# Layer 0 into attention 1: gating a cycle sooner, query heads in the last cycle, the last batch's chain between the first items, and the mask in tiles

### What is the reference?

```python
# layer 0
x = x + attn0(cond0(x))            # x W_adapter^T; 32 heads of 16, causal, rotary
x = x + ffn0(lora0(x))             # adapter down and up; router scores of 64 experts,
                                   # softmax over the top 16, z * gate, then B_w
# layer 1, first half
y    = masked mean of x over the first length[b] features
gate = sigmoid(conv1d(y, 5 taps))  # one value per token
h    = x * gate
q, k, v = h @ w_qkv                # 32 query heads, 8 key and value heads of 128
p    = softmax(q k^T * scale - slope * sqrt(distance), causal)
x    = x + (p v) @ w_o
# layer 1, second half: paged attention and quantised MLP, unchanged
```

### What does the change do?

The gating of x by ACT, with its split into high and low parts, starts in the middle of the second to last layer 0 cycle instead of at its end. The first four query heads are laid in the last cycle. The rest of batch 7's output, router and expert chain is laid between attention items 0 to 3, in one function for each engine, and heads 4 to 7 behind it. Heads 8 and on move one item later. The low parts of the first group's attention weights go from DVE to POOL. The mask is written by 16 products of 32 by 32 identity tiles for each half of a batch's heads, each with 512 columns, instead of four 128 by 128 ones; the mask itself is stored once per quarter and broadcast over four heads. The diff, cut to its core; DVE's order follows that of PE:

```diff
-    put("causal", np.where(p[None, :] <= p[:, None], 0.0, NEG))
+    put("quarter", p[:, None] % 32 + 32 * np.arange(4)[None, :])
...
-        causalb = area(17984, GH * P // 2).bitcast(BF16)
+        causalb = area(17984, GH * P // 2).bitcast(BF16).rearrange("p (c n) -> p c n", c=4)
...
@@ -385,9 +388,16 @@
                             pe.wait_ge(s_prec, 2)
                         else:
                             pe.wait_ge(s_tm, b)
+                    else:
+                        pe.wait_ge(a1_qc, 3)
+                        pe.wait_ge(s_tm, b)
                     pe.wait_ge(s_pr, QUADS * b + 4)
-                for r in range(4):
-                    pe.matmul(bank(r), identb[:], causalb, start=True, stop=True, skip_group_check=True)
+                for c in range(4):
+                    for r in range(4):
+                        rows = slice(32 * r, 32 * r + 32)
+                        pe.matmul(heads(PS[32 * c:32 * c + 32, r, :], 4), identb[rows, rows],
+                                  causalb[rows, c, :].unsqueeze(1).broadcast_to([32, 4, P]),
+                                  start=True, stop=True, skip_group_check=True)
                 for t in range(2):
                     for r in range(4):
                         mm = pe.matmul(bank(r, 2 * P, t * 2 * P), qT0[32 * r:32 * r + 32, b % 2, 2 * u + t, :],
...
+                    turn_gated(2)
                 probs_transposes(b, 7)
                 if b + 2 < B:
                     y_product(b + 2, (3,))
                 weighted(b, 1)
+                if b + 2 == B:
+                    turn_gated(3)
 
             def last_cycle(b):
                 scores(b, 0)
-                out_product(b - 1, 7)
-                turn_gated(1)
+                project_q_head(0)
+                out_product(b - 1)
                 probs_transposes(b, 0)
                 probs_transposes(b, 1)
-                x_transposes(b - 1, 7)
+                x_transposes(b - 1)
+                project_q_head(1, (0, 1, 2))
+                conv_and_down(b - 1)
+                project_q_head(1, (3,))
                 probs_transposes(b, 2)
-                conv_and_down(b - 1, 7)
+                router_scores(b - 1)
+                project_q_head(2, (0, 1))
                 probs_transposes(b, 3)
+                project_q_head(2, (2, 3))
+                z_product(b - 1)
                 scores(b, 1)
-                pe.wait_ge(a1_xl, 2)
+                zg_transposes(b - 1)
                 weighted(b, 0)
-                router_scores(b - 1, 7)
-                turn_gated(2)
-                turn_gated(3)
-                z_product(b - 1)
-                zg_transposes(b - 1)
                 ffn_out(b - 1)
                 probs_transposes(b, 4)
                 probs_transposes(b, 5)
-                project_q_head(0)
+                project_q_head(3)
                 probs_transposes(b, 6)
                 probs_transposes(b, 7)
+                turn_gated(4)
+                conv_alone(b - 1)
                 weighted(b, 1)
+
+            def first_items(b):
+                project_kv1(0)
+                out_product(b, 7)
+                turn_k1(0)
+                turn_gated(5)
+                scores1(0)
+                x_transposes(b, 7)
+                project_kv1(1)
+                conv_and_down(b, 7)
+                turn_gated(6)
+                router_scores(b, 7)
+                turn_k1(1)
+                turn_probs1(0)
+                scores1(1)
+                weigh1(0)
+                project_kv1(2)
+                z_product(b, 1)
+                turn_k1(2)
+                project_out1(0)
+                turn_probs1(1)
+                scores1(2)
+                zg_transposes(b, 1)
+                weigh1(1)
+                project_kv1(3)
+                project_out1(1)
+                turn_k1(3)
+                turn_probs1(2)
+                scores1(3)
+                ffn_out(b)
+                weigh1(2)
+                project_kv1(4)
+                conv_alone(b)
+                project_out1(2)
+                turn_k1(4)
+                turn_probs1(3)
+                turn_gated(7)
+                weigh1(3)
+                project_kv1(5)
+                for n in range(GH, 2 * GH):
+                    project_q_head(n)
 
             y_product(0)
             project_q(0)
...
@@ -588,26 +652,9 @@
             for b in range(B - 1):
                 cycle(b)
             last_cycle(B - 1)
-            turn_gated(4)
-            project_kv1(0)
-            out_product(B - 1)
-            turn_k1(0)
-            project_q_head(1, (0, 1))
-            x_transposes(B - 1)
-            project_q_head(1, (2, 3))
-            conv_and_down(B - 1)
-            turn_gated(5)
-            project_q_head(2, (0, 1))
-            router_scores(B - 1)
-            z_product(B - 1, 5)
-            project_q_head(2, (2, 3))
-            turn_gated(6)
-            project_q_head(3, (0, 1))
-            zg_transposes(B - 1, 5)
-            project_q_head(3, (2, 3))
-            return ffn_out, last_conv
-
-        def dve_layer0(dve, lo_of_gated, lo_of_weights1, lo_of_out_weights1, lo_of_v1):
+            first_items(B - 1)
+
+        def dve_layer0(dve, lo_of_gated, lo_of_weights1, lo_of_v1, softmax_max1, normalise1, lo_of_probs1, lo_of_o1, add1):
             ch = Chain(dve, s_dve0)
 
             def lo_of_weight0(w, k):
...
-                                  ALU.mult).then_inc(s_msk, 1)
+                for c in range(4):
+                    mask = dve.tensor_scalar(causalb[:, c, :], cst["iota"][:, 0:P], cst["quarter"][:, c:c + 1], -NEG,
+                                             ALU.is_gt, ALU.mult)
+                mask.then_inc(s_msk, 1)
                 ch.link(dve.tensor_reduce(parity, cst["hmask"].rearrange("p (h e) -> p e h", e=2), AX, ALU.add))
                 dve.tensor_scalar(parity, parity, -float(HD0) ** -0.5, None, ALU.mult).then_inc(s_msk, 1)
                 dve.tensor_copy(identb[:], ident).then_inc(s_msk, 1)
...
+                lo_of_o1(2)
+                gate_alone(b)
+                lo_of_v1(4)
+                normalise1(3)
+                gate_ready(b)
+                add1(2)
+                lo_of_probs1(3)
+                lo_of_o1(3)
+                lo_of_gated(7)
+                for part in range(GH):
+                    lo_of_weights1(1, part)
...
-                exps(b, 1)
-                hi_of_gated(1)
-                exps(b, 2)
-                exps(b, 3)
+                for j in range(4):
+                    exps(b, j)
                 probT_copy(b, 0)
                 probT_copy(b, 1)
-                xT_copy(b - 1, 7)
+                q_head_copy(0)
+                xT_copy(b - 1)
+                gate(4)
+                hi_of_weights1(0, GH)
                 probT_copy(b, 2)
                 probT_copy(b, 3)
-                gate(2)
-                gate(3)
-                exps(b, 4)
+                q_head_copy(1)
                 gate_exp(b - 2)
+                q_head_copy(2)
                 router_exp(b - 1)
-                exps(b, 5)
-                hi_of_gated(2)
-                hi_of_gated(3)
                 zgT_copy(b - 1)
-                exps(b, 6)
-                probT_copy(b, 4)
-                exps(b, 7)
+                for j in range(4, QUADS):
+                    exps(b, j)
+                    if j == 6:
+                        probT_copy(b, 4)
                 probT_copy(b, 5)
-                gate(4)
+                q_head_copy(3)
                 probT_copy(b, 6)
                 probT_copy(b, 7)
-                q_head_copy(0)
-                hi_of_weights1(0, GH)
+                hi_of_gated(4)
+                gate_exp(b - 1)
+                gate(5)
+
...
+                hi_of_o1(0)
+                exps1(1)
+                kv_copies1(2)
+                kT_copy1(2)
+                hi_of_probs1(1)
+                zgT_copy(b, 1)
+                hi_of_o1(1)
...
             dve.tensor_scalar(pos[:], clen[:], cst["token"], None, ALU.add).then_inc(s_row0, 1)
 
         def pool_tables(pool):
+            def lo_of_weights1(part):
+                pool.wait_ge(a1_wh, part + 1)
+                a, b = (part * P, part * P + P) if part < GH else (GH * HD, QKV)
+                pool.tensor_tensor(w_qkv[1][:, :, a:b], stage_qkv[:, :, a:b], w_qkv[0][:, :, a:b],
+                                   ALU.subtract).then_inc(a1_wl, 1)
+
+            def lo_of_out_weights1(h):
+                pool.wait_ge(a1_woh, h + 1)
+                pool.tensor_tensor(w_out[1][:, h, :], stage_out[:, h, :], w_out[0][:, h, :],
+                                   ALU.subtract).then_inc(a1_wol, 1)
 
             hh = HD // 2
             ch = Chain(pool, s_chp)
@@ -1076,6 +1208,11 @@
                 if w:
                     ch.link(pool.tensor_scalar(angle[:, w, :], angle[:, w, :], float(np.pi / 2), None, ALU.add))
```

(245 more changed lines are left out.)

77 lines of the change are left out of this document (22 added, 55 removed).

### What does the profiler show before the change?

How to read it: one execution, slowest core, us unless ns; L and a number is a source line. 1 busy time by engine, 2 the same in 40 slices (tenths; PEclk the granted TensorE clock), 3 DMA queues, 4 the chain that set the end, 5 groups by cost and what they waited for, 6 DMA issues and landing times.

```text
span 2127.6 us, 35433 instructions
## 1 busy us (share of the span) xinstructions
PE 2030.9 (95%) x12241; PEld 1714.6 (81%) x12264; DVE 1538.7 (72%) x3387; ACT 1333.8 (63%) x3810; POOL 812.6 (38%) x803
## 2 busy tenths in 40 slices
PE   6999977999999999989999999999999999999985
PEld 5777755888888888868888888888888888888863
DVE  5566753566566555557788888887878888888887
ACT  3566662455455445446677776777767767777785
POOL 4100001400000000005666666666666666666773
PEclk9999998999999999989999999999999999999997
DMA  8011101011011001101111121111111111112000
GB/s 295 26 51 46 51 1 69 5 56 65 31 35 65 30 26 50 55 13 67 31 60 52 32 82 31 62 51 33 61 50 46 67 32 62 51 31 82 28 31 30
DMA packets 45009, 108.65 MB, mean 51 GB/s; under 512 B 15634, under 2 KB 21010, under 8 KB 40354
## 3 DMA queue, kind: packets, MB, share of 16 engines
q1 hardware_dynamic: 28450, 72.80, 9.8%
q0 software_dynamic: 16384, 33.59, 5.2%
HBM read 103.20 MB, written 3.15 MB: 50 GB/s over the span
## 4 chain that ended last, share of the span: by engine, by line
PE 86%; DVE 8%; ACT 4%; issue 1%; DMA 0%; POOLq 0%; POOL 0%; SPq 0%; DVEq 0%; ACTq 0%
PE PS L1510 10%; PE PS L1414 8%; PE PS L1522 8%; PE PS L1276 8%; PE PS L1336 7%; PE PS L1477 7%; PE PS L1495 6%; PE PS L1428 4%; PE PS L1289 4%; PE PS L1480 3%; PE PS L344 3%; PE PS L1304 3%; PE PS L1321 2%; PE PS L488 2%; PE PS L334 2%
## 5 line engine op out<-in xcount | busy, mean ns | idle before, releaser
L2342 POOL DMA_INDIRECT kcache<-in_kcache,rows x256 | 250.9, 980 | 564.1 <-DVE x_res L1655 493.4
L2350 POOL DMA_INDIRECT vcache<-in_vcache,rows x256 | 257.5, 1006 | 139.9 <-PE PS L1304 64.2
L1816 DVE CUSTOM_DVE_ANT_0 pr<-PS,ffn_weights,sm 128x640 f32<-128x640 f32 x256 | 225.4, 885 | 96.4 <-PE PS L1480 96.4
L2195 ACT ACTIVATE pr<-pr,sm 128x640 f32<-128x640 f32 x256 | 212.5, 830 | 36.8 <-DVE sm L1816 36.1
L1832 DVE TENSOR_TENSOR prT_lo<-PS,prT_hi 128x512 fp32r<-128x512 f32 x320 | 209.0, 686 | 34.3 <-ACT prT_hi L2206 28.6
L2206 ACT ACTIVATE prT_hi<-PS 128x512 fp32r<-128x512 f32 x320 | 178.2, 597 | 60.8 <-PE PS L1495 60.3
L1495 PE MATMUL PS<-consts,pr 128*128 128x128 f32 x1280 | 172.9, 273 | 3.1 <-DVE prT_lo L1832 2.1
L1495 PEld LDWEIGHTS PS<-consts,pr 128*128 128x128 f32 x1280 | 149.8, 141 | 28.1 <-DVE prT_lo L1832 3.6
L2356 POOL TENSOR_TENSOR vcached_lo<-vcache,vcached_hi 128x512 fp32r<-128x512 f32 x64 | 83.3, 1301 | 223.7 <-ACT vcached_hi L2178 223.7
L2058 ACT ACTIVATE pr<-pr,sm 128x128 f32<-128x128 f32 x256 | 99.7, 391 | 105.6 <-DVE sm L1645 105.6
L1477 PE MATMUL PS<-kT_lo,qT_hi 128*128 128x320 f32 x512 | 154.1, 309 | 0.0
(11 more groups left out here) (322 smaller groups left out, 6359.3 us busy)
## 6 DMA issues: line engine op xcount, KB each, us to landing
arena<-in_wqkv SPq DMA_DIRECT2D x16, 1536.0 KB, 6.4
arena<-in_wo SPq DMA_DIRECT2D x16, 1024.0 KB, 5.4
arena<-in_wcT SPq DMA_DIRECT2D x8, 1024.0 KB, 5.7
kcache<-in_kcache,rows POOLq DMA_INDIRECT x256
vcache<-in_vcache,rows POOLq DMA_INDIRECT x256
arena<-in_xT SPq DMA_DIRECT2D x8, 256.0 KB, 6.2
x_res<-in_x SPq DMA_DIRECT2D x1, 2048.0 KB, 14.8
ffn_weights<-in_alibi SPq DMA_DIRECT2D x2, 1024.0 KB, 5.9
```

What stands on the lines that cost most here:

```text
L1816: dve.tensor_tensor_reduce(pr2[:, h, :].rearrange("p (a n) -> p a n", a=2), PS[:, SCORE_BANK[h]:SCORE_BANK[h] + 2, 0:HALF], keymask[:, b, ...
L2195: act.activation(pr2[:, h, :], pr2[:, h, :], ACT.Exp, bias=nm2[:, h:h + 1], scale=-1.0, accum_out=rs2[:, h:h + 1]).then_inc(a2_ex, 1)
L2342: pool.indirect_dma_start(out=kcache[:, c, :], out_offset=None, in_=T["kcache"], in_offset=bass.IndirectOffsetOnAxis(ap=rows[:, g, b, c:c ...
L2350: pool.indirect_dma_start(out=vcache[:, c, :], out_offset=None, in_=T["vcache"], in_offset=bass.IndirectOffsetOnAxis(ap=rows[:, g, b, c:c ...
```

### How fast was the old version?

| quantity | before |
|---|---|
| time, median of 3 runs | 2124.57 us (2123.82 to 2127.34) |
| profiled execution | 2129.42 us, span 2127.6 us |
| TensorE (PE) busy | 2030.9 us, 95% of the span |
| VectorE (DVE) busy | 1538.7 us, 72% |
| ScalarE (ACT) busy | 1333.8 us, 63% |
| GpSimd (POOL) busy | 812.6 us, 38% |
| PE share of the chain that ended last | 86% |
| granted clock of the run | 0.979 |

### What happened to the run time?

The edit saved 1.7% of the run time.

The changed kernel takes 2089.28 us (median of 4 runs, 2087.98 to 2092.57) beside 2125.60 us for the kernel before on the same chip: a ratio of 0.9832, with a 95% interval from 0.9814 to 0.9849. It is faster by 36.3 us. The profiled execution took 2088.90 us with a span of 2087.1 us, 40.5 us less than the profiled span before.

What follows compares the result with a forecast made beforehand. The prediction took the kernel to be bound by TensorE. Waits (18 us), clock (6 us) and mask (2 us) sum to 26 us off 2124.6 us, so it forecast 2099 us, with a range from 2087 to 2114 us.

Steps and rivals of the forecast that it cites:

- 18 of the 29.1 us of waiting: From 260 to 380 us: filler between dependent steps takes about 18 us of TensorE's 29.1 us of waiting away.
- moving the low parts of the weights to GpSimd: GpSimd, idle in the steady cycles, takes over the low parts and VectorE leaves the path; no size of its own.
- 6 of at most 13.2 us: From 260 to 380 us: about 6 us come back of the lower clock's cost, at most 13.2 us.
- a good part of the low clock would stay: From 260 to 380 us: only about 6 us of the clock's 13.2 us upper bound were expected to go.
- 2 us in all: Mask over 16 halves: 0.81 us down to 0.54 us each, about 4 us saved, counted as 2 us.
- 34 ns: Pace per mask tile, taken from the weighted sum's 512 column tiles, busy for 17.3 us; sixteen tiles take 0.54 us.
- halved again: The mask's saving of about 4 us over 16 halves was counted as 2 us.
- The feared other side: Mask tiles don't overlap: 3.4 us per half instead of 0.81 us, adding 41 us, about 2140 us; chance of slower 0.08.
- reordering there brings nothing: Steady cycles: TensorE is busy 118.95 of 120 us at full clock, so a new order gains nothing.
- 18 + 6 + 2 = 26 us: Whole kernel: waits 18 us, clock 6 us and mask 2 us come off 2124.6 us, giving 2098.6 us.

Runs made afterwards that it cites:

- the repeat: The changed kernel as it is, timed again on another chip against the kernel before: 2091.67 us, ratio 0.9813.

### Why was the prediction right, and where a step of it was off?

**The main cause.** The kernel became 36.3 us faster mainly because TensorE's waits at the turn from layer 0 to attention 1 were covered with independent work, and because the low clock went with them. Over the same piece of work, from the first mask of the last layer 0 cycle to the first scores of attention item 4, TensorE's waits fell from 25.1 to 5.3 us and the mean granted clock rose from 0.90 to 1.00. With the new order of work alone, and the old mask, that piece took 86.1 us in place of 119.6 us, and the kernel 2101.61 us beside 2133.40 us before on the same chip. With three parts of the order taken back (heads 0 to 3 behind the last cycle, batch 7's chain ahead of the items, the weight splits on VectorE) and the rest kept, the kernel took 2119.43 us, 27.8 us over the changed kernel's 2091.67 us on the chip where both were timed. The largest of the three is the laying of the chain between items 0 to 3: without it the kernel took 2109.78 us, and that piece of work was 16.3 us longer. With heads 0 to 3 taken out of the last cycle it was 6.8 us longer. The mask brought the rest, about 10 us on top of the new order.

**Waits.** The prediction said that 18 of the 29.1 us of waiting from 260 to 380 us would go. Over the same work, 19.8 of 25.1 us went. That step was right. Its reason was right as well: the dependent steps on VectorE and ScalarE remain and are covered. With the chain ahead of the items, the same work waits 16.5 us instead of 5.3 us. The prediction also said that moving the low parts of the weights to GpSimd would take VectorE off the path. With them back on VectorE the kernel took 2094.30 us beside 2091.67 us, which the spread of the runs doesn't tell apart, and the same work 1.7 us more: this part is small, if it is there.

**The clock.** The prediction took 6 of at most 13.2 us. Measured over the same work it is 10.2 us: TensorE was busy 94.5 us at a mean clock of 0.90 before and 80.3 us at 1.00 after, of which 4.0 us is less work. Two pairs of traces that differ in the order alone give 10.8 us with the old mask on both sides and 11.6 us with the mask in tiles on both. The step that failed is the assumption that a good part of the low clock would stay. None was left there, and the longest wait of that turn is 1.3 us now. The expert product of batch 6, which stood behind waits of 3.0 and 0.7 us, took 6.71 us before and 3.63 us now.

**The mask.** The prediction counted 2 us in all, from 0.81 us for a mask before and 0.54 us after; this term was too small as well. The group of 0.81 us holds the records of three of the mask's four products; all four take 0.97 us. Sixteen tiles take 0.36 us, 22.5 ns each, where the prediction put 34 ns. So a mask saves about 0.60 us. With the mask alone the kernel took 2126.08 us beside 2133.40 us, 7.3 us less. Added to the new order it is worth about 10 us, 2101.61 to 2091.67 us, on two chips whose kernel before differs by 0.8 us. The pace of 34 ns was taken from tiles of another shape and kind (128 by 32, fp32), and the saving was halved again on no row. The feared other side, tiles that run one after another at 3.4 us a mask, didn't come. The Trainium skill, page "TensorEngine Tiling (Array Packing)", section Key Properties, says that different tiles can run their weight loads and products in parallel; the trace agrees, with 16 products of 512 columns in 0.36 us.

**The steady cycles.** The prediction said that reordering there brings nothing, since TensorE is 99% busy. With the old mask that holds but for 0.1 us: cycles 1 to 5 take 32.48 us in the new order and 32.60 us in the old. With the short mask it doesn't: 31.38 us in the new and 32.00 us in the old. The router chain on VectorE was just hidden before. The shorter mask exposed it by up to 0.8 us a cycle, and with the value projection split around the router scores that wait is gone. About 0.5 us a cycle, some 3 us over six cycles, comes from this joint effect.

**The sum.** 18 + 6 + 2 = 26 us was forecast, 2099 us. The same terms measured in the traces are 19.8 us of waits, 10.2 us of clock and 16 times 0.60 us, 9.6 us, of mask: 39.6 us beside 40.5 us less span. The medians of the time differ by 36.3 us. The direction and the mechanism held, and the sum fell short by the clock and the mask, both sized too small. Some 4 us of the new order's gain, 31.8 us less 27.8 us across two chips, are in none of the three parts that were taken back. Their cause stays open; the gating a cycle sooner was not taken back by itself.

### What carries over to other kernels?

At a turn between stages, lay the long dependent chain of the old stage between the items of the new one; each is the other's filler, and what it gives is the waits plus the clock lost with them, which here was half as much again (19.8 and 10.2 us). When a saving shortens TensorE's work between two steps of a chain on another engine, look at how much slack that chain has: in a steady cycle half of this mask's saving, 0.6 of 1.2 us, was lost until something was moved in between. This mask, laid as 32 by 32 tiles over all rows and columns, cost 0.36 us in place of 0.97 us for the full-size products.

### What did the runs show of the hardware that was not expected?

The clock can fall in one execution and not in another of the same program after the same wait. In cycle 0 the transposes of the probabilities wait the same 2.41 us on VectorE in both traces of the changed kernel. Earlier waits differ: the two last before 60 us are 3.4 and 1.5 us in the first trace, 2.8 and 2.7 us in the second. The first half of cycle 0, first in the trace of the result, then in that of the repeat:

```profile
61.90:77.00 15.10, 12.08 (x145) 10.69 (x144) 6.12 (x13) 9.76 (x40) 1.21 (x2) 0.77 0.01 1
```

```profile
61.70:74.00 12.30, 9.27 (x155) 7.85 (x155) 6.18 (x13) 9.81 (x40) 1.57 (x2) 1.00 0.00 1
```

The half cycle took 15.1 us at a granted clock of 0.77 and 12.3 us at 1.00. So two single traces can differ by 3 us in the first cycle alone. And waits don't always lower the clock: with heads 0 to 3 laid behind the last cycle, that cycle was busy only 20.7 of 27.8 us and kept full speed, with its longest wait 2.8 us.
